# A graph network's segment sums: one second multiplication for each group that meets two tiles

**Profile.** The page is one execution under the profiler, slowest core; times in us unless marked ns, Lnnn a source line. Parts: engine busy times, 40 slices in busy tenths (PEclk is TensorE's granted clock), DMA queues, the critical chain, the costliest instruction groups (busy, mean ns, idle before and its releaser), DMA issues.

```text
span 3398.6 us, 70103 instructions
## 1 busy us (share of the span) xinstructions
PE 3148.9 (93%) x9820; PEld 1694.5 (50%) x9821; DVE 1785.3 (53%) x5065; ACT 1657.9 (49%) x2513; POOL 2376.9 (70%) x2508
## 2 busy tenths in 40 slices
PE   8399999999999979999999989978999999999999
PEld 8244444444444435454445445534555555555554
DVE  8644444444444435555555555544555555555554
ACT  0144555555545434555545555534555555555554
POOL 0277777777777757777777777747777777777772
PEclk9999999999999989999999999989999999999999
DMA  4777777777777767888887888857777777777773
GB/s 162 278 226 234 235 235 235 235 235 236 235 234 236 226 189 238 245 256 249 249 248 243 248 248 249 250 187 222 230 236 235 231 238 231 232 229 232 227 222 110
DMA packets 357061, 783.24 MB, mean 230 GB/s; under 512 B 137457, under 2 KB 137586, under 8 KB 356296
## 3 DMA queue, kind: packets, MB, share of 16 engines
q0 software_dynamic: 199680, 654.47, 63.8%
q10 hardware_dynamic: 55824, 102.78, 8.6%
q1 hardware_dynamic: 100792, 19.61, 3.0%
HBM read 725.26 MB, written 51.38 MB: 229 GB/s over the span
## 4 chain that ended last, share of the span: by engine, by line
PE 49%; POOL 28%; issue 14%; DMA 4%; ACT 2%; ACTq 1%; DVE 1%; POOLq 1%; DVEq 0%; PEldq 0%
POOL rows L361 28%; PE agg_ps L916 20%; PE prod_ps L861 8%; PE agg_ps L913 6%; PE agg_ps L914 5%; PE prod_ps L865 5%; DMA rows<-table,src_slot 3%; PE turn_ps L833 2%; PE turn_ps L877 1%; ACT part_hi L509 1%; PE agg_ps L885 1%; PE turn_ps L875 1%; DMA table<-rows 1%; PE agg_ps L895 0%; ACT hi_ps L506 0%
## 5 line engine op out<-in xcount | busy, mean ns | idle before, releaser
L361 POOL DMA_INDIRECT rows<-table,src_slot x2496 | 2369.8, 949 | 964.3 <-issue 926.2
L506 ACT ACTIVATE hi_ps<-rows 128x512 fp32r<-128x512 f32 x1248 | 707.3, 593 | 1266.8 <-DMA rows<-table,src_slot 837.8
L916 PE MATMUL agg_ps<-rows,whole_hot 128*128 128x512 f32 x2496 | 1201.0, 604 | 0.0
L767 DVE TENSOR_TENSOR part_lo<-rows,hi_ps 128x512 fp32r<-128x512 f32 x1248 | 800.9, 681 | 640.0 <-ACT hi_ps L506 638.5
L913 PE MATMUL agg_ps<-part_hi,onehot 128*128 128x512 f32 x1248 | 661.0, 530 | 173.9 <-ACT part_hi L509 156.0
L916 PEld LDWEIGHTS agg_ps<-rows,whole_hot 128*128 128x128 f32 x2496 | 482.5, 193 | 368.6 <-issue 312.1
L509 ACT ACTIVATE part_hi<-rows 128x1024 fp32r<-128x1024 f32 x624 | 649.5, 1041 | 0.0
L761 DVE TENSOR_SCALAR onehot<-window,dst_rel 128x128 fp32r<-128x128 bf16 x1248 | 318.6, 307 | 602.6 <-issue 492.5
L914 PE MATMUL agg_ps<-part_lo,onehot 128*128 128x512 f32 x1248 | 499.9, 401 | 0.0
L913 PEld LDWEIGHTS agg_ps<-part_hi,onehot 128*128 128x128 f32 x1248 | 239.1, 192 | 407.1 <-issue 378.5
L761 DVE TENSOR_SCALAR whole_hot<-window,dst_rel 128x128 f32<-128x128 bf16 x1248 | 316.3, 304 | 0.0
(11 more groups left out here) (112 smaller groups left out, 1835.6 us busy)
## 6 DMA issues: line engine op xcount, KB each, us to landing
rows<-table,src_slot POOLq DMA_INDIRECT x2496, 3.8
mine<-table ACTq DMA_DIRECT2D x147, 256.0 KB, 4.4
table<-z ACTq DMA_DIRECT2D x98, 256.0 KB, 4.2
pair<-x_rows ACTq DMA_DIRECT2D x49, 256.0 KB
y_rows<-z ACTq DMA_DIRECT2D x49, 256.0 KB
src_slot<-src_cols SPq DMA_DIRECT2D x632, 2.0 KB, 3.2
rows<-x_rows SPq DMA_DIRECT2D x3, 2048.0 KB, 19.9
table<-rows ACTq DMA_DIRECT2D x3, 2048.0 KB, 15.6
```

Source lines behind the costliest of these rows:

```text
L361: pool.indirect_dma_start(rows[:, s, c * D:(c + 1) * D], None, table[layer], bass.IndirectOffsetOnAxis(ap=src_slot[:, s, c:c + 1], axis=0))\
L506: act.activation(hi_ps[:, (s * PAIRED + c) % HI_BANKS, :], rows[:, s, c * D:(c + 1) * D], ACT.Copy).then_inc(hi_ps_made, 1)
L767: dve.tensor_tensor(part_lo[:, s % SPLIT, c * D:(c + 1) * D], rows[:, s, c * D:(c + 1) * D], hi_ps[:, (s * PAIRED + c) % HI_BANKS, :], ALU ...
L916: last = pe.matmul(to, hot, rows[:, s, c * D:(c + 1) * D], start=False, stop=False)
```

**Starting point.**

| | before |
|---|---|
| time, median of 3 | 3404.96 us (3402.98 to 3407.68) |
| profiled execution | 3400.64 us, its span 3398.6 us |
| TensorE busy | 3148.9 us (93%), 9820 records |
| VectorE busy | 1785.3 us (53%) |
| ScalarE busy | 1657.9 us (49%) |
| GpSimd busy | 2376.9 us (70%), 2508 records |
| DMA | 783.24 MB, mean 230 GB/s |
| mean granted TensorE clock | 0.981 |

**Computes.**

```python
def _gcn_layer(x, W, b, src, dst, n_nodes):      # twice, with relu
    h = x @ W
    deg = segment_sum(ones, dst) + 2.0
    dinv = rsqrt(deg)
    msgs = h[src] * (dinv[src] * dinv[dst])[:, None]
    agg = segment_sum(msgs, dst, num_segments=n_nodes)
    return agg + h * (2.0 * dinv * dinv)[:, None] + b

x = _layernorm(x + gcn_gcn(x))
x_l = x @ W_l.T + b_l
out = segment_sum(x_l[src], dst) / maximum(deg, 1)[:, None] + x @ W_r.T
x = _layernorm(x + out)
```

**Patch.** At the start the kernel also works out for each group how many of its chunks reach past the lowest tile (`ends_over`), and whether any boundary of tiles falls so that more than one chunk straddles (`mixed`; then the kernel takes its general path). From this comes the number k of the chunk that straddles. The destinations of the chunks behind k are lowered by 128, so that their one-hots are those of the next tile. In a group that meets two tiles TensorE opens the next bank first, multiplies each chunk once, into the bank that k picks for it, closes the first tile, and multiplies chunk k a second time, in whole fp32, with one one-hot for the next tile.

```diff
+            def note_ranges():
+
+                link(dve.tensor_copy(chunk_tile.rearrange("p m a c -> p m (a c)"), chunk_tile_i))
+                link(dve.tensor_reduce(group_notes[:, 0, :], chunk_tile[:, 0], AX.X, ALU.min))
+                link(dve.tensor_reduce(group_notes[:, 1, :], chunk_tile[:, 1], AX.X, ALU.max))
...
+                link(dve.tensor_tensor(ends_over, chunk_tile[:, 1], lowest, ALU.is_gt))
+                link(dve.tensor_tensor(begins_over, chunk_tile[:, 0], lowest, ALU.is_gt))
...
+                link(dve.tensor_reduce(group_notes[:, 2, :], ends_over, AX.X, ALU.add))
+                dve.tensor_reduce(group_notes[:, 3, :], mixed[:, :, 0:CHUNKS - 1], AX.X, ALU.max).then_inc(raw_made, 1)
+
             for n, (a, b, place) in enumerate(pieces):
+                if n == min(2, len(pieces) - 1):
+                    note_ranges()
...
+            for c in range(1, CHUNKS):
+                link(dve.tensor_scalar(later, lo_all[:, GROUPS:2 * GROUPS], float(c), float(P), ALU.is_lt, ALU.mult))
+                link(dve.tensor_tensor(rel[:, :, c], rel[:, :, c], later, ALU.subtract))
...
                                 dve.wait_ge(split_free, dve.snap(next_used[s % NEXTS]))
-                                for c in range(CHUNKS):
-                                    made = dve.tensor_scalar(hot_of(onehot_next, whole_hot_next, s % NEXTS, c), window[:, P:2 * P],
-                                                             dst_rel[:, bass.ds(i * BODY + (s * CHUNKS + c), 1)], None,
-                                                             ALU.is_equal)
-                                made.then_inc(onehot_next_made, 1)
+                                k = dve.value_load(ranges[0:1, bass.ds(3 * GROUPS + i * SLOTS + s, 1)], min_val=0,
+                                                   max_val=CHUNKS - 1)
+                                dve.tensor_scalar(straddle_hot[:, s % NEXTS, :], window[:, P:2 * P],
+                                                  dst_rel[:, bass.ds(i * BODY + (s * CHUNKS) + k, 1)], None,
+                                                  ALU.is_equal).then_inc(straddle_hot_made, 1)
...
+                def bank_of(t, k, c):
+
+                    pe.reg_alu(past[c], k, c, ALU.subtract)
+                    pe.reg_alu(past[c], past[c], 31, ALU.logical_shift_right)
+                    return pe.snap((t + pe.snap(past[c], min_val=0, max_val=1)) % SUMS)
...
-                            add_chunks(lo, s, onehot, whole_hot, s % SPLIT, range(CHUNKS - 1))
                             with pe.If(hi > lo):
-                                add_chunks(lo, s, onehot, whole_hot, s % SPLIT, range(CHUNKS - 1, CHUNKS))
-                                finish(lo)
+                                open_next(lo)
+                                k = pe.value_load(ranges[0:1, bass.ds(3 * GROUPS + i * SLOTS + s, 1)], min_val=0,
+                                                  max_val=CHUNKS - 1)
+                                add_chunk(pe.snap(lo % SUMS), s, 0)
+                                for c in range(1, CHUNKS):
+                                    add_chunk(bank_of(lo, k, c), s, c)
+                                close(lo)
                                 v = pe.snap(pe.snap(met_two) + 1)
                                 pe.reg_mov(met_two, v)
-                                pe.wait_ge(onehot_next_made, v)
-                                last = add_chunks(hi, s, onehot_next, whole_hot_next, s % NEXTS, range(CHUNKS))
-                                last.then_inc(split_free, 1)
+                                pe.wait_ge(straddle_hot_made, v)
+                                pe.matmul(agg_ps[:, bass.ds(hi % SUMS, 1), :], straddle_hot[:, s % NEXTS, :],
+                                          rows[:, s, bass.ds(k * D, D)], start=False, stop=False).then_inc(split_free, 1)
```

More of the change, by code:

```diff
@@ L45, in gnn_program @@
     LAST = TILES - 1
-    NUMBERS = 3 * GROUPS + 1
-    FIRST = SPLIT * PAIRED * D * 2 + (SPLIT + NEXTS) * CHUNKS * P
+    NUMBERS = 4 * GROUPS + 1
+    FIRST = SPLIT * PAIRED * D * 2 + SPLIT * CHUNKS * P + NEXTS * P
     assert n_nodes % P and GROUPS > SLOTS
@@ L52, in gnn_program @@
     table = [nc.dram_tensor(f"table{n}", (ROWS, D), fp32, kind="Internal").ap() for n in range(3)]
-    raw_dram = nc.dram_tensor("raw_ranges", (2, GROUPS), i32, kind="Internal").ap()
+    raw_dram = nc.dram_tensor("raw_ranges", (4, GROUPS), fp32, kind="Internal").ap()
     range_dram = nc.dram_tensor("ranges_dram", (1, NUMBERS), i32, kind="Internal").ap()
@@ L75, in gnn_program @@
         onehot = sb("onehot", [P, SPLIT, PAIRED, P], fp32r)
-        onehot_next = sb("onehot_next", [P, NEXTS, PAIRED, P], fp32r)
         whole_hot = sb("whole_hot", [P, SPLIT, CHUNKS - PAIRED, P], fp32)
-        whole_hot_next = sb("whole_hot_next", [P, NEXTS, CHUNKS - PAIRED, P], fp32)
+        straddle_hot = sb("straddle_hot", [P, NEXTS, P], fp32)
         weight_a = sb("weight_a", [P, KD, D], fp32)
@@ L130, in gnn_program, with small @@
         assert at[0] <= FIRST
-        raw_i = notes[:, 0:2 * GROUPS].bitcast(i32)
-        raw_f = notes[:, 2 * GROUPS:4 * GROUPS]
+        raw_f = notes[:, 0:4 * GROUPS]
         assert NUMBERS <= 2 * D
-        group_range = pair[:, 0, 0:2 * HALVES].bitcast(i32).rearrange("p (m a) -> p m a", m=2)
-        range_i = pair[:, 1, 0:2 * HALVES].bitcast(i32).rearrange("p (m a) -> p m a", m=2)
+        pair_flat = pair[:, :, :].rearrange("p a f -> p (a f)")
+        WIDE = HALVES * CHUNKS
+        def small(at, width):
+            return pair_flat[0:GROWS, at * WIDE:at * WIDE + width]
+        chunk_range = small(0, 2 * WIDE).bitcast(i32).rearrange("p (m a) -> p m a", m=2)
+        chunk_tile_i = small(2, 2 * WIDE).bitcast(i32).rearrange("p (m a) -> p m a", m=2)
+        chunk_tile = small(4, 2 * WIDE).rearrange("p (m a c) -> p m a c", m=2, c=CHUNKS)
+        ends_over = small(6, WIDE).rearrange("p (a c) -> p a c", c=CHUNKS)
+        begins_over = small(7, WIDE).rearrange("p (a c) -> p a c", c=CHUNKS)
+        mixed = small(8, WIDE).rearrange("p (a c) -> p a c", c=CHUNKS)
+        group_notes = small(9, 4 * HALVES).rearrange("p (m a) -> p m a", m=4)
         masked_f = notes[:, 4 * GROUPS:4 * GROUPS + NUMBERS]
-        masked_i = pair[:, :, :].rearrange("p a f -> p (a f)")[0:1, 0:NUMBERS].bitcast(i32)
+        masked_i = pair_flat[0:1, 0:NUMBERS].bitcast(i32)
         steps_f = bias[0:1, 0:GROUPS]
@@ L143, in gnn_program @@
         keep = rstd[0:1, 2:3]
-        lo_all = agg_sb[:, 0:GROUPS + 1]
-        lo_raw = aggT[:, 0:GROUPS + 1].bitcast(i32)
+        lo_all = agg_sb[:, 0:2 * GROUPS + 1]
+        lo_raw = aggT[:, 0:2 * GROUPS + 1].bitcast(i32)
+        later = spread[:, :, :].rearrange("p n c -> p (n c)").bitcast(fp32)[:, 0:GROUPS]
         agg_ps = pb("agg_ps", [P, SUMS, D])
@@ L197, in gnn_program @@
         mine_loaded = [sem(f"mine_loaded{n}") for n in range(3)]
-        onehot_next_made = sem("onehot_next_made")
+        straddle_hot_made = sem("straddle_hot_made")
         turned = [sem(f"turned{n}") for n in range(3)]
@@ L292, in _ @@
             sp.wait_ge(raw_made, 1)
-            sp.dma_start(raw_dram.rearrange("m (a p) -> p m a", p=GROWS), range_i[0:GROWS],
+            sp.dma_start(raw_dram.rearrange("m (a p) -> p m a", p=GROWS), group_notes,
                          allow_slow_non_contiguous=True).then_inc(raw_stored, 16)
             sp.wait_ge(raw_stored, 16)
-            sp.dma_start(raw_i, raw_dram.rearrange("m (o g) -> o (m g)", o=1)).then_inc(raw_loaded, 16)
+            sp.dma_start(raw_f, raw_dram.rearrange("m (o g) -> o (m g)", o=1)).then_inc(raw_loaded, 16)
             sp.wait_ge(masked_made, 1)
@@ L304, in _ @@
               .then_inc(lo_loaded, 16)
-            sp.dma_start(lo_raw[:, GROUPS:GROUPS + 1], range_dram[0:1, NUMBERS - 1:NUMBERS].to_broadcast([P, 1]))\
+            sp.dma_start(lo_raw[:, GROUPS:2 * GROUPS + 1], range_dram[0:1, 3 * GROUPS:NUMBERS].to_broadcast([P, GROUPS + 1]))\
               .then_inc(lo_loaded, 16)
@@ L587, in _ @@
             dve.wait_ge(group_rows_loaded, 16)
[L588 to L591, removed]
+            dst_chunks = dst_g[0:GROWS].rearrange("p a (c e) -> p (a c) e", e=P)
+            link(dve.tensor_reduce(chunk_range[:, 0, :], dst_chunks, AX.X, ALU.min))
+            link(dve.tensor_reduce(chunk_range[:, 1, :], dst_chunks, AX.X, ALU.max))
+            link(dve.tensor_scalar(chunk_tile_i, chunk_range, 7, None, ALU.arith_shift_right))
             dve.tensor_copy(dst_rel[:, :], dst_c)
@@ L597, in _ @@
             link(dve.reciprocal(dinv[:, :], degree[:, :]))
+            def note_ranges():
+                link(dve.tensor_copy(chunk_tile.rearrange("p m a c -> p m (a c)"), chunk_tile_i))
+                link(dve.tensor_reduce(group_notes[:, 0, :], chunk_tile[:, 0], AX.X, ALU.min))
+                link(dve.tensor_reduce(group_notes[:, 1, :], chunk_tile[:, 1], AX.X, ALU.max))
```

(57 more changed lines are left out.)

**Effect.** Slower: a run takes 1.2% more time than it did.

The changed kernel takes 3447.65 us (median of 4, 3443.42 to 3448.54) against 3405.54 us for the kernel before: a ratio of 1.0122, with a 95% interval of 1.0104 to 1.0139. It is slower by 1.2%, where 1% faster was forecast.

A forecast was written before the change was run, and what follows sets the result against it. GpSimd's gathers were taken to bound layers 0 and 1, TensorE layer 2. Gathers 19 us shorter plus tail 16 us shorter, less 2 us at the start, gave 33 us saved: 3371 us, range 3354 to 3391.

The forecast's parts named there:

- What bounds the kernel: GpSimd, with a gather every 1.25 us, sets the time in layers 0 and 1; TensorE, busy throughout, sets layer 2.
- What the change takes off TensorE: In layer 2, about 1.8 us of multiplications from each of 48 groups that meet two tiles, 85 us in all.
- The gathers 19 us and the tail 16 us shorter: Layer 2's gathers end 19 us earlier, then GpSimd limits; the work behind the last gather needs about 41 us, not 57.5.
- The start: Some ten small VectorE operations ahead of the table's pieces delay the first gather by about 2 us.
- The strongest way to the other side: In groups meeting two tiles, TensorE's sequencer work costs 0.5 us beyond the 1.8 saved: 24 us added, 3429 us; slower: 0.06.

**Why the prediction was wrong.**

**The main cause.** In a group that meets two tiles the changed kernel works out three bank numbers in TensorE's registers, each with an address for its multiplications. With this choice left out and every multiplication kept, the kernel took 3367.93 us instead of 3447.65. Each set against the kernel before as it was timed beside it, that is 34.8 us faster instead of 42.1 us slower: the choice costs 76.9 us, more than twice what the saved multiplications bring, or 1.6 us for each of the 48 such groups of layer 2. With all the register work kept and the bank forced to be the same, it took 3447.07 us. This is shown, and the switching of banks itself is ruled out by the same pair. 1.6 us is a lower bound for the three choices, since without them GpSimd, and no longer TensorE, sets the pace. More code to load is not the reason: the profiler's instruction queue moved 752 packets, 6.16 MB, in the kernel before, in the changed one and in the one without the choice.

**What bounds the kernel: right.** The forecast said that GpSimd, with a gather every 1.25 us, sets layers 0 and 1 and TensorE layer 2. GpSimd issued 240 gathers in 300 us of layer 1 before and after, and nearly all of the change in the span is in layer 2. That in layer 2 it would still be TensorE's array, and not its sequencer, is the step below.

**What the change takes off TensorE: right, but counted as if it were the whole of TensorE's work.** The forecast took 1.8 us of multiplications from each of 48 groups, 85 us (48 times 1.79 is 86). The multiplications did go: TensorE's busy time between 2600 and 3200 us fell from 600 to 545 us. The step that failed is the next one: the sum set nothing against these 85 us for the sequencer, the part of TensorE that reads its instructions and does the register work. The tile's period in layer 2 (from the start of one tile's product to the next, mean over some 40 tiles between 2400 and 3300 us) rose from 22.07 to 23.04 us, while its multiplications fell to about 20.3 (22.07 less 1.8), so about 2.7 us of every tile is time in which the array is not kept supplied; the records show 2.1 us of it as idle time (54.8 us in 600). Cutting the remaining second multiplication to a quarter left the start of the next group where it was, 1.98 us on, and the time at 3450.43 us.

**The gathers 19 us and the tail 16 us shorter: wrong for the changed kernel, right for its multiplications.** The gathers of layer 2 took 1096.6 us instead of 1039, and the tail 58.6 us instead of 41. With the bank choice left out they were 1041.4 us and 37.2 us, and the kernel's 3367.93 us lies 3 us from the forecast 3371. The profile had carried that part of the sum, though some of the closeness is luck: the gathers came 17.0 us shorter against 19, the tail 20.3 us against 16, and layer 2 began 3.0 us late against 2.

**The start: 2 us forecast, 5.0 us measured.** The first gather moved from 140.97 to 145.97 us. The chain of work that ends in the first gather shows where they arose: the new operations put VectorE back by 1.5 us ahead of the third piece of the table, issuing the last stores of the table took ScalarE's queue 4.6 us instead of 2.1, and the last store landed 18.3 us after its issue instead of 17.3. Why the stores were issued and landed later, no run took apart.

**The strongest way to the other side was the right mechanism, mis-sized, and given 0.06.** It said that the register work might cost 0.5 us more than the 1.8 us saved, 3429 us. The measured time is 18.7 us above that: layer 2's gathers and the tail grew by 39.3 us together, 0.8 us a group instead of 0.5. The kernel before gave a reason to doubt and the forecast passed it over: full busy time on TensorE says that the array was never left waiting, and not how much room the sequencer had. The same kind of register work, with the load of a number, added to the kernel before with all its multiplications kept, cost 23.3 us there.

By the Trainium skill, Advanced Engine Details and Errata, section Sequencer Loop, a sequencer pushes engine instructions into a queue and executes control instructions in ucode itself. The traces fit it: the profile lists register work among no engine's busy time, and here it shows as idle time of the array ended by "issue" (nothing that the profile shows was waited for), 0.96 and 0.77 us in the tile looked at. That the array still runs through the group with the register work and falls idle behind it also fits a queue: the tile's products and turns, 7.7 us of array work, would let the sequencer get ahead, and the group would use that lead up. No run varied this lead, so it is argued and not shown.

**Ruled out.** Moving all first multiplications of a group behind the branch cost the kernel before nothing (3404.34 against 3402.76 us). Both this order and the early opening of the next bank were kept when only the choice of banks was left out, and that kernel was fast (3367.93 us). Not loading k, the number of the straddling chunk, as well made no difference then (3367.49 us). What stays open: whether that order adds to the loss beside the register work, how the 1.6 us divide over the register operations and addresses, and whether a cheaper choice, such as bank numbers or addresses worked out ahead of the loop, keeps what the multiplications save. It wasn't tried.

**What to carry to other kernels.**

Where multiplications are traded for addresses chosen at run time, the engine has two limits, its array and its sequencer, and both have to be added up for the stretch between two places where the sequencer can get ahead. A busy share of 100% tells the first and hides the second: look for stretches where the same group of instructions starts behind an idle time, as its distance there, where no other engine is waited for, is more likely the sequencer's own. A saving is best tested by leaving the choice out and keeping the arithmetic, which here took one run and split the whole loss from the whole gain.

**What the runs showed of the hardware.**

- Three bank numbers chosen on TensorE, each with two register operations, a sum and a remainder, cost at least 1.6 us together with their addresses (76.9 us over 48 groups), nearly twice the time that one whole fp32 chunk of 128x512 takes the array (0.86 us, from the 2.65 us of a group with two split chunks of 0.47 us each).
- Without a lead (behind an idle time, or right behind a group that meets two tiles) a group of eight multiplication records takes longer than its array work: in the changed kernel 3.67 us from one group's start to the next, and with the choice of banks left out 3.22 us (2724.99 to 2728.21 us), against 2.65 us where the array is kept supplied. In layer 0 of the kernel before, where TensorE waits for rows, 3.27 us are seen (315.65 to 318.92 us). All three end in an idle time ended by "issue"; that the sequencer sets them is the reading, not measured apart.

```profile
315.65 0.49 PE L913 MATMUL agg_ps<-part_hi,onehot 128*128 128x512 f32 x1 [0.97 <-ACT part_hi L509]
...
318.92 0.49 PE L913 MATMUL agg_ps<-part_hi,onehot 128*128 128x512 f32 x1 [0.38 <-issue]
```

- Accumulating the chunks of a group into two banks (up to the straddling chunk into one, those behind it into the other) rather than into one made no difference to the time (3447.65 and 3447.07 us).
